# Perceiver layer on one core: the fill of self-attention's first and last pairs moved, the output projection in six banks with the norm turns inside its tiles, and unread products ahead of the self-attention stage

**Profile.** The page is one execution under the profiler, slowest core; times in us unless marked ns, Lnnn a source line. Parts: engine busy times, 40 slices in busy tenths (PEclk is TensorE's granted clock), DMA queues, the critical chain, the costliest instruction groups (busy, mean ns, idle before and its releaser), DMA issues.

```text
span 2882.8 us, 56825 instructions
## 1 busy us (share of the span) xinstructions
PE 2842.1 (99%) x22865; PEld 1375.7 (48%) x22865; DVE 2030.8 (70%) x2470; ACT 1831.9 (64%) x3012; POOL 27.8 (1%) x38
## 2 busy tenths in 40 slices
PE   8999999999999999999999999999999998999999
PEld 4544444444444444444444444444444434444444
DVE  8677777777777777777777777777777787366541
ACT  5676666666666666677666666666666674363640
POOL 0000000000000000000000000000000000000110
PEclk9999999999999999999999999999999999999999
DMA  4200000000000000112000000000000003202740
GB/s 177 101 30 30 29 29 29 29 29 29 29 29 29 29 29 30 45 60 73 29 29 29 29 29 29 29 29 29 29 29 29 30 1 113 85 1 79 240 134 31
DMA packets 29563, 139.19 MB, mean 48 GB/s; under 512 B 3488, under 2 KB 3488, under 8 KB 21280
## 3 DMA queue, kind: packets, MB, share of 16 engines
q1 hardware_dynamic: 29472, 137.92, 13.8%
HBM read 135.81 MB, written 2.10 MB: 48 GB/s over the span
## 4 chain that ended last, share of the span: by engine, by line
PE 97%; DVE 2%; ACT 1%; issue 0%; DMA 0%; ACTq 0%; DVEq 0%
PE ps L1350 61%; PE ps L1411 16%; PE ps L1509 14%; PE ps L1445 1%; PE ps L1379 1%; PE ps L1387 1%; PE ps L721 1%; PE ps L740 1%; PE ps L730 1%; ACT arena L1057 0%; PE ps L1342 0%; PE ps L1423 0%; DVE bn L1115 0%; DVE arena L1123 0%; DVE arena L644 0%
## 5 line engine op out<-in xcount | busy, mean ns | idle before, releaser
L1350 PE MATMUL ps<-arena 128*128 128x256 f16 (+1 forms) x11088 | 1822.1, 320 | 3.3 <-DVE arena L1129 1.5
L1057 ACT ACTIVATE arena<-ps,arena 128x512 f32<-128x512 f32 x2048 | 1239.4, 689 | 644.2 <-PE ps L1509 633.7
L1350 PEld LDWEIGHTS ps<-arena 128*128 128x128 f16 x11088 | 1046.7, 98 | 839.9 <-issue 266.0
L1319 DVE TENSOR_TENSOR arena<-arena 128x2048 f32<-128x2048 f32 x504 | 1152.7, 2287 | 323.8 <-ACT arena L1057 323.4
L1411 PE MATMUL ps<-arena 128*32 128x512 f32 x4096 | 493.9, 598 | 4.1 <-DVE arena L1263 3.7
L1509 PE MATMUL ps<-arena 32*128 32x512 f16 x6144 | 429.6, 377 | 2.1 <-ACT arena L1057 1.6
L1247 DVE TENSOR_TENSOR arena<-ps,arena 128x512 f32<-128x512 f32 x248 | 171.4, 691 | 126.6 <-PE ps L1411 126.6
L1411 PEld LDWEIGHTS ps<-arena 128*32 128x32 f32 x4096 | 106.6, 109 | 264.5 <-issue 260.1
L1509 PEld LDWEIGHTS ps<-arena 32*128 32x128 f16 x6144 | 115.7, 92 | 234.5 <-issue 94.0
L1109 DVE SCALAR_TENSOR_TENSOR arena<-arena 128x1024 f16<-128x1024 f32 x128 | 155.7, 1218 | 7.2 <-ACT arena L923 7.2
L923 ACT ACTIVATE arena<-arena 128x1024 f16<-128x1024 f32 x128 | 137.6, 1078 | 0.0
(11 more groups left out here) (96 smaller groups left out, 839.2 us busy)
## 6 DMA issues: line engine op xcount, KB each, us to landing
arena<-in_ctx_t SPq DMA_DIRECT2D x64, 1024.0 KB, 4.8
arena<-in_wqkv_t SPq DMA_DIRECT2D x24, 512.0 KB, 3.9
arena<-in_wg_t SPq DMA_DIRECT2D x22, 512.0 KB, 3.5
arena<-in_wu_t SPq DMA_DIRECT2D x22, 512.0 KB, 4.5
arena<-in_wd_t SPq DMA_DIRECT2D x22, 512.0 KB, 4.8
arena<-in_wkv_t SPq DMA_DIRECT2D x16, 512.0 KB, 12.2
arena<-in_wq_t SPq DMA_DIRECT2D x8, 512.0 KB, 9.6
arena<-in_wproj_t SPq DMA_DIRECT2D x8, 512.0 KB, 3.5
```

Source lines behind the costliest of these rows:

```text
L1057: nc.scalar.activation(probs_of(s, u)[:, j], ps[:, SCORES + j, :], ACT.Exp, scale=rs_key[b][:, t, head:head + 1]).then_inc(probs_ready, 1)
L1319: ins = nc.vector.tensor_tensor(acc, acc, p_flat, ALU.add)
L1350: return nc.tensor.matmul(dst, left[a](d), right[b_](d), start=(i == 0), stop=last_item)
```

**Timings so far.**

| | before |
|---|---|
| median of 3 runs | 2890.63 us (2887.25 to 2890.64) |
| the profiled execution's own time | 2884.7 us |
| its span | 2882.8 us |
| busy: TensorE, VectorE, ScalarE | 2842.1, 2030.8, 1831.9 us |
| chain that ended last | PE 97%, DVE 2%, ACT 1% |
| granted TensorE clock from 2390 to 2400 us, 2400 to 2410 us, 2410 to 2420 us | 0.80, 0.86, 1.00 |

**Computes.**

```python
x = x + _L0_xattn_ref(_layernorm(x, axis=-1), ctx_2048, L0_xattn_Wq, L0_xattn_Wk, L0_xattn_Wv)
x = x + _L0_attn_ref(_layernorm(x, axis=-1), L0_attn_Wqkv, L0_attn_Wproj)
x = x + _L0_ffn_ref(_layernorm(x, axis=-1), L0_ffn_wq_gate, L0_ffn_s_gate, ...)

def _L0_attn_ref(x, Wqkv, Wproj):        # x: (1, 512, 1024), 16 heads of 64
    q, k, v = jnp.split(x @ Wqkv.T, 3, axis=2)
    ...
    scores = jnp.einsum('bhqd,bhkd->bhqk', q, k) / jnp.sqrt(jnp.float32(HEAD_DIM))
    scores = jnp.where(causal[None, None, :, :], scores, -jnp.inf)
    weights = jax.nn.softmax(scores, axis=-1)
    out = jnp.einsum('bhqk,bhkd->bhqd', weights, v)
    return out.transpose(0, 2, 1, 3).reshape(B, S, E) @ Wproj.T

def _L0_ffn_ref(x, ...):
    gate = jax.nn.silu(_qlinear(x, wq_gate, s_gate))
    return _qlinear(gate * _qlinear(x, wq_up, s_up), wq_down, s_down)
```

**Change tried.** In the first pair of self-attention the filling products are spread over all four steps, the third too, and the last two pairs' query tiles are finished earlier; the first scores wait for one copied tile less, and the turn that shares that tile's bank waits for it instead. The output projection's first tile begins one step earlier, in smaller parts. The output projection uses six banks in place of four, a tile waits for the addition three tiles back, and the turns of normalized tokens stand inside tiles 4, 5 and 7. VectorE computes its low parts after tiles 3, 5 and 6. Ahead of the first turn of the self-attention stage TensorE runs 18 products whose result nothing reads, and 7 behind it.

```diff
-        SA_FILL = 4 * [(6, 7, 0, 11)] + [(5, 5, 0, 6), (4, 4, 0, 8), (5, 5, 0, 6)]
+        SA_FILL = [(4, 5, 5, 10)] + 3 * [(6, 7, 0, 11)] + [(6, 6, 0, 6), (6, 5, 0, 7), (6, 6)]
...
-            return (SA_Q, 0)[k] if k < 2 else WORK + k % 2
+            return (SA_Q, 0, WORK, WORK + 1, SA_OUT, SA_Q, WORK, WORK + 1)[k]
...
                 f_check(k)
-                if t >= 1 and h == 0:
-                    ln_low(t - 1, 2, xb_hl, FRONT_LN3)
+                if k in (3, 5, 6):
+                    ln_low({3: 0, 5: 1, 6: 2}[k], 2, xb_hl, FRONT_LN3)
...
+            def unread_products(count):
+
+                for k in range(count):
+                    nc.tensor.matmul(ps[:, WORK, :], ident16[:, :], wqkv[0][0][:, 0, 0:512], start=True, stop=True)
+
+            pe.wait_ge(w_split, W_SA + DC)
+            unread_products(18)
             transpose_tokens(0, FRONT_LN2, norm_b, 1)
+            unread_products(7)
...
                     if t == 0:
-                        pe.wait_ge(work_out, SA_FIRST + max(i - 1, 0))
+                        pe.wait_ge(work_out, SA_FIRST + i - 1)
...
                     at_least(pe, sa_turned_out, 2 * m)
+                    if m == 0:
+                        pe.wait_ge(work_out, SA_FIRST)
...
-                if k == SA_STEPS - TT:
+                if k == SA_STEPS - TT - 1:
                     pe.wait_ge(w_split, len(w_jobs))
                     pe.wait_ge(sa_out_split, PAIRS - 3)
                     pe.wait_ge(work_out, SA_FIRST + PAIRS - 2)
                     proj_items(0, 0, 6)
+                if k == SA_STEPS - TT:
+                    proj_items(0, 6, 9)
                 if k == SA_STEPS - TT + 1:
-                    proj_items(0, 6, 12)
+                    proj_items(0, 9, 14)
                 if k == SA_STEPS - 1:
                     pe.wait_ge(sa_out_split, PAIRS - 2)
-                    proj_items(0, 12, 18)
+                    proj_items(0, 14, 18)
...
-                if k >= 4:
-                    pe.wait_ge(proj_added, k - 1)
-                proj_items(k, 0, 3 * DC)
-                if k == 3:
-                    transpose_tokens(0, FRONT_LN3, norm_b, 2)
-                elif t >= 2 and h == 0:
-                    transpose_tokens(t - 1, FRONT_LN3, norm_b, 2)
+                if k >= 5:
+                    pe.wait_ge(proj_added, k - 3)
+                turned = {4: (0, 12), 5: (1, 18), 7: (2, 10)}.get(k)
+                cut = turned[1] if turned else 3 * DC
+                proj_items(k, 0, cut)
+                if turned:
+                    transpose_tokens(turned[0], FRONT_LN3, norm_b, 2)
+                    proj_items(k, cut, 3 * DC)
...
             pe.wait_ge(front_free, FRONT_LN3 + 2 * (TT - 1))
             pe.wait_ge(short.hi, f_no["gate", 1] + 1)
+            pe.wait_ge(proj_added, 2 * TT - 2)
```

**After the run.** The kernel needs nearly the same time, 0.46% less.

| | before | after |
|---|---|---|
| median of 5 runs | 2887.41 us (2886.26 to 2890.64) | 2874.97 us (2874.72 to 2875.09) |
| ratio of after to before | | 0.9954 (0.994 to 0.9968) |
| the profiled execution's own time | 2884.7 us | 2874.72 us |
| its span | 2882.8 us | 2872.9 us |

The kernel became 12.4 us faster by the medians. Two things stand out. The executions of before differ by 4 us, those of after by 0.4. And the two profiled executions differ by 10.0 us only, less than the medians.

What follows compares the result with a forecast made beforehand. The prediction took TensorE to bound the kernel, its chain of waits having 97% of the span. Its terms, 2.4 + 3.0 + 3.9 = 9.3 us won, gave 2881.3 us, range 2876 to 2887.

Steps and rivals of the forecast that it cites:

- Idle time in self-attention: Self-attention's start, first pair and last query tile: shorter waits for TensorE, less 0.5 us given back, win 3.0 us together.
- Idle time in the output projection: Output projection: six banks and turns inside later tiles win back 3.9 of 4.1 us of TensorE's waits.
- the listed idle time: Output projection: TensorE waits 3.5 us for norm tiles and 0.6 us for a bank.
- Clock ahead of the projections: Ahead of the self-attention projections: unread products hold the clock; products win 1.6 us, turns about 0.8, together 2.4 us.
- The counter-forecast: Clock falls despite unread products, about 5 us beyond both gaps; new idle time offsets that removed; about 2897 us; slower 0.03.
- The three terms: Ahead of the projections 2.4 us, self-attention 3.0 us, output projection 3.9 us: 9.3 us won in all.

**Why the forecast was right about the change and wrong about the time.**

The main cause of the gain is that TensorE is no longer left idle in self-attention and in the output projection, and runs unread products while it waits ahead of the projections. That gave two things: 7.3 us of idle time, and the clock, 4 to 5 us in a typical execution. With the clock alone held (unread products in every wait, order unchanged) the kernel took 2882.24 us, 4 to 5 us less than the medians of the kernel before, 2886.18 and 2887.23 us. From there it is another 7.3 us to the changed kernel's 2874.97 us, as the idle time won in the two timelines (2.7 and 4.7 us).

- *Idle time in self-attention, 3.0 us forecast.* Right but for 0.3 us: the two timelines show 2.7 us. The first scores stopped waiting for a copy, a new wait of 0.27 us opened behind them, the 1.62 us wait in the first pair shrank to 0.54, the 1.80 us wait ahead of the last pair vanished, and the thinner last pair gave 0.4 us back (a wait of 0.87 in place of 0.45).
- *Idle time in the output projection, 3.9 us forecast of 4.1.* The mechanism was right, the size low: 4.7 us. No turn waits there any more. The gain is more than the listed idle time: TensorE's groups overlap by 0.1 to 0.2 us in the timeline where nothing waits, 14.42 us of products from 2601.49 and the next turn already at 2615.74, for instance, and each of the five waits had also cost that overlap.
- *Clock ahead of the projections, 2.4 us forecast.* Right: 2.2 us in the profiled executions. The products won 1.5 us and the turns 0.9, for which the forecast had 0.8 although 1.97 - 1.04 us is 0.9; the gap behind the turns grew by 0.2. With the unread products alone left out of the changed kernel it took 2877.70 us, 2.7 us more. The counter-forecast, that the clock would fall in spite of them, did not happen: the granted clock was 1.00 there. Its terms, 5 us on 2890.63 us, give 2895.6 us and not the 2897 that it named.
- *The step that failed: the slow clock was priced ahead of the projections alone and put at nothing behind the other waits, where the one trace at hand showed no fall.* The three terms, 9.3 us, were then taken off a median of 2890.63 us, of three executions, as if it had lost no more than the profiled execution of 2884.7 us. It had lost 5.9 us more; 2887.41 us, the median of five, had lost 2.7 us more. In 28 executions of the kernel before, the mean granted clock over the span was 0.998 up to 2886.48 us, 0.997 from 2886.97 to 2889.97 us and 0.996 from 2890.36 us on.

Where the clock can fall, the trace with only the unread products ahead of the projections added shows: behind the waits of 1.62 us in the first pair, 1.80 us ahead of the last pair and 2.24 us in the output projection, each fall costing 1.65 to 1.7 us, with executions on four levels about 1.6 us apart, from 2882.35 to 2887.16 us. The change removes two of these waits and shortens the first to 0.54 us, and no such fall is left in its trace; the forecast had counted these waits as idle time alone. The loss ahead of the projections is not the same each time either, 2.2 to 3.4 us in four traces. How the 2.7 us of the median are shared between the two is not shown, as the kernel before has one trace.

Taken off the profiled execution's own 2884.7 us, the 9.3 us give 2875.4, and 2874.97 was measured. That this is so close is in part luck: the terms were off by 0.2 and 0.3 us one way and 0.8 the other.

It was the idle waits and not the order that cost the clock. With the output projection's part alone the clock still fell in self-attention in the trace (2881.20 us, executions 4.1 us apart). With the moved fill alone it fell in the output projection (2884.39 us, 3.1 us apart). With unread products in these waits and the old order it fell nowhere while TensorE had work, and eleven executions agreed within 0.3 us.

The Trainium skill says, in "TensorE: Matmul & The Clock Gate", section "What's actually happening", that the number of slow matmuls at the start of one kernel varies from run to run. The traces here agree in the middle of a kernel: from the turns behind the norm's wait to the end of the first 24 products it took 10.33, 10.48, 11.31 and 11.51 us in the traces of four kernels with the same instructions there and no unread products, and 8.10 us with them. Behind the shorter waits whole stretches of slow clock are there in one execution and missing in another.

What stays open is which property of a wait decides whether the clock falls in an execution: waits of the same length stood with a fall in one trace and without one in another, and nothing was varied at them but the presence of the products.

**What to carry to other kernels.**

Where executions of one kernel differ by a few us in distinct steps, look at the mean granted clock of each execution, and stretch by stretch in more than one trace: a wait that costs nothing but its length in one execution can cost the clock in the next. Terms read from one trace are to be taken off that execution's own time, and what the median has above it is to be priced by itself. Products that nobody reads, no longer than the wait they stand in, show what the clock at that wait is worth, 4 to 5 us for all the waits of this kernel; the change, whose order removes or shortens most of them, won that and 7.3 us of idle time too.

**What the runs showed of the hardware.**

The granted clock fell to the lower of its two levels, 1.2 GHz of 2.4 (0.50 in a stretch of 2.5 us behind the wait of 2.24 us, in two traces), after single waits of 1.62 to 2.24 us on a TensorE that was busy nearly all of the time before and after, in some executions and not in others. One such fall cost 1.6 to 1.7 us in three traces. Unread products cost nothing measurable while they were no longer than the wait: with 58 of them the kernel was as fast as the fastest execution with the first 25 (2882.24 and 2882.35 us).
